# Slot attention and mixture of experts: sums of the attention weights made and inverted on 77 partitions

### Which function is being tuned?

```python
for _ in range(3):
    sn = rmsnorm(slots, slot_norm_w)
    scores = einsum('bkd,bmd->bkm', sn @ Wq.T, k_proj) * D ** -0.5
    attn = softmax(scores, axis=-2)                       # over the 512 slots k
    attn = attn / (sum(attn, axis=-1, keepdims=True) + 1e-6)   # over the 77 rows m
    updates = einsum('bkm,bmd->bkd', attn, v_proj)
    slots = gru_cell(updates, slots, ...)
```

### What was edited?

The 77 reciprocals of the row sums get a further row: partitions 64 to 95 of `rsum` are set to the epsilon ahead and rows 0 to 76 are overwritten, and row 77 of `work` slots 4 and 5 is set to 1. One fp32 matmul with the reciprocals as stationary operand, repeated over 77 columns, then gives sum + epsilon on all 77 partitions in SUMB, and one reciprocal on VectorE inverts the 77x512 numbers in place. The four column sums, their add, reciprocal and split, and the spread of the sums by selectors go. The split of the RMS factors moves from VectorE to GpSimd, and the high part of the expert weights from VectorE to ScalarE.

```diff
 # GpSimd
-                    pool.wait_ge(sum_spread, k + 1)
+                    pool.wait_ge(rms_copied, k + 2)
...
-                    nc.gpsimd.tensor_tensor(fac[:, 0:NT], stat[:, 0:NT], powers[:], ALU.pow).then_inc(rms_ready, 1)
+                    nc.gpsimd.tensor_tensor(fac[:], stat[:], powers[:], ALU.pow).then_inc(rms_ready, 1)
...
+                    nc.gpsimd.tensor_tensor(fac_hl[:, 0:NT], fac[:], units[:], ALU.mult).then_inc(fac_hi, 1)
+                    pool.wait_ge(fac_hi, k + 3)
+                    nc.gpsimd.tensor_tensor(fac_hl[:, NQ:NQ + NT], fac[:], fac_hl[:, 0:NT].bitcast(fp32),
+                                            ALU.subtract).then_inc(fac_split, 1)
 # ScalarE
                 fill()
+                if on(0, LAST):
...
+                    part = bass.ds(k * WPART, WPART)
+                    nc.scalar.activation(w_hi[:, part], w_ffn[:, part], ACT.Copy).then_inc(w_hi_ready, 1)
 # VectorE
-                    dve.wait_ge(sum_spread, k + 1)
+                    dve.wait_ge(sum_inverted, k + 1)
...
-                    nc.vector.tensor_scalar(w_hi[:, part], w_ffn[:, part], 1.0, None, ALU.mult).then_inc(w_hi_ready, 1)
...
                     dve.wait_ge(attn_summed, k + 2)
-                    nc.vector.tensor_scalar(stat[:, NT:NQ], SMALL[:, NT:NQ], SUM_EPS, None, ALU.add).then_inc(sum_arg, 1)
-                    dve.wait_ge(sum_arg, k + 2)
-                    nc.vector.reciprocal(fac[:, NT:NQ], stat[:, NT:NQ]).then_inc(sum_ready, 1)
...
-                    nc.vector.tensor_copy(fac_hl[:, 0:NQ], fac[:]).then_inc(fac_hi, 1)
-                    dve.wait_ge(fac_hi, k + 3)
-                    nc.vector.tensor_tensor(fac_hl[:, NQ:2 * NQ], fac[:], fac_hl[:, 0:NQ].bitcast(fp32),
-                                            ALU.subtract).then_inc(fac_split, 1)
+                    nc.vector.reciprocal(SUMB[0:M, :], SUMB[0:M, :]).then_inc(sum_inverted, 1)
 # TensorE
-                    for j in range(NT):
-                        last = nc.tensor.matmul(SMALL[:, NT + j:NT + j + 1], expo[:, p, j * P:(j + 1) * P],
-                                                rsum[:, p:p + 1], start=True, stop=True)
-                    last.then_inc(attn_summed, 1)
+                    nc.tensor.matmul(SUMB[0:M, :], rsum[0:M + 1, p:p + 1].broadcast_to([M + 1, M]),
+                                     work[0:M + 1, 4 + p, :], start=True, stop=True).then_inc(attn_summed, 1)
...
-                if on(-1, STEPS - 2):
-                    for j in range(NT):
-                        last = nc.tensor.matmul(SUMB[:, j * P:(j + 1) * P], sel[:, NT + j, :], fac_row[:],
-                                                start=True, stop=True)
-                    last.then_inc(sum_spread, 1)
```

### What does the profiler show before the change?

The page is one execution under the profiler, slowest core; times in us unless marked ns, Lnnn a source line. Parts: engine busy times, 40 slices in busy tenths (PEclk is TensorE's granted clock), DMA queues, the critical chain, the costliest instruction groups (busy, mean ns, idle before and its releaser), DMA issues.

```text
span 249.4 us, 3960 instructions
## 1 busy us (share of the span) xinstructions
PE 235.7 (94%) x1181; PEld 184.8 (74%) x1181; DVE 207.2 (83%) x499; ACT 168.5 (68%) x310; POOL 109.7 (44%) x95
## 2 busy tenths in 40 slices
PE   7998999999999999999899799999999999999993
PEld 5756788888888888868567666788677886778871
DVE  6578858888988888898999998898988889875561
ACT  4774387776877777676757556868568685687760
POOL 6535435355344554122056642354433544345640
PEclk9998899999999999999999999999999999999999
DMA  6950000000000000000000000010000100001001
GB/s 183 328 159 3 0 0 1 3 0 1 0 0 0 0 0 3 0 0 4 0 1 0 0 0 4 0 42 0 1 3 0 42 0 0 0 0 43 3 0 42
DMA packets 7934, 5.39 MB, mean 22 GB/s; under 512 B 435, under 2 KB 7407, under 8 KB 7919
## 3 DMA queue, kind: packets, MB, share of 16 engines
q1 hardware_dynamic: 6687, 4.62, 6.5%
q10 hardware_dynamic: 1232, 0.59, 0.9%
HBM read 4.16 MB, written 1.05 MB: 21 GB/s over the span
## 4 chain that ended last, share of the span: by engine, by line
PE 47%; DVE 19%; issue 18%; POOL 9%; ACT 3%; DVEq 0%; POOLq 0%; ACTq 0%
PE bank L948 11%; PE bank L949 10%; PE bank L950 10%; POOL g_lo L334 8%; DVE work L931 4%; PE bank L1026 3%; PE bank L1041 3%; PE bank L1067 2%; DVE xn_tok L577 2%; PE bank L1059 2%; POOL ln_r L273 2%; ACT g_hi L494 1%; DVE zd L625 1%; PE bank L956 1%; DVE g_lo L858 1%
## 5 line engine op out<-in xcount | busy, mean ns | idle before, releaser
L334 POOL TENSOR_TENSOR g_lo<-work,g_hi 128x512 fp32r<-128x512 f32 x40 | 52.5, 1316 | 66.3 <-ACT g_hi L494 66.1
L494 ACT ACTIVATE g_hi<-work 128x512 fp32r<-128x512 f32 x72 | 45.2, 628 | 24.9 <-DVE work L931 24.2
L931 DVE TENSOR_TENSOR work<-work,bank 128x512 f32<-128x512 f32 x64 | 43.4, 681 | 12.6 <-ACT work L518 12.1
L518 ACT ACTIVATE work<-bank 128x512 f32<-128x512 f32 x72 | 42.0, 588 | 7.6 <-PE bank L950 7.5
L948 PE MATMUL bank<-g_lo,w_hi 128*128 128x512 f32 x72 | 30.2, 420 | 4.2 <-POOL g_lo L334 1.6
L948 PE MATMUL bank<-in_lo,w_hi 128*128 128x512 f32 (+1 forms) x72 | 29.7, 412 | 0.0
L949 PE MATMUL bank<-in_hi,w_lo 128*128 128x512 f32 (+1 forms) x72 | 28.5, 395 | 0.0
L950 PE MATMUL bank<-in_hi,w_hi 128*128 128x512 f32 (+1 forms) x72 | 28.4, 395 | 0.0
L949 PE MATMUL bank<-g_hi,w_lo 128*128 128x512 f32 x72 | 28.4, 395 | 0.0
L950 PE MATMUL bank<-g_hi,w_hi 128*128 128x512 f32 x72 | 28.4, 394 | 0.0
L858 DVE TENSOR_TENSOR g_lo<-work,g_hi 128x512 fp32r<-128x512 f32 x32 | 22.4, 700 | 3.4 <-ACT g_hi L494 3.1
(11 more groups left out here) (154 smaller groups left out, 558.3 us busy)
## 6 DMA issues: line engine op xcount, KB each, us to landing
x_tok<-in_x_dram SPq DMA_DIRECT2D x4, 256.0 KB, 4.8
w_ffn<-in_L_ffn_Wu_dram SPq DMA_DIRECT2D x1, 1024.0 KB, 7.6
out_dram<-h_t SPq DMA_DIRECT2D x4, 256.0 KB, 2.3
w_ffn<-in_L_ffn_W_dram SPq DMA_DIRECT2D x2, 128.0 KB, 6.4
gru_nat<-in_L_xattn_gru_wih_dram ACTq DMA_DIRECT2D x1, 192.0 KB, 4.0
gru_nat<-in_L_xattn_gru_whh_dram ACTq DMA_DIRECT2D x1, 192.0 KB, 4.4
ctx_tok<-in_ctx_dram SPq DMA_DIRECT2D x1, 154.0 KB
wk_nat<-in_L_xattn_Wk_dram ACTq DMA_DIRECT2D x1, 64.0 KB, 3.0
```

The lines of the kernel that those rows point to most:

```text
L334: nc.gpsimd.tensor_tensor(g_lo[:, f % HLR, :], gc[:, f % GR, :], g_hi[:, f % HLR, :].bitcast(fp32), ALU.subtract).then_inc(g_lo_ready, 1)
L494: nc.scalar.activation(g_hi[:, f % HLR, :], src[:, f % GR, :], ACT.Copy).then_inc(g_hi_ready, 1)
L518: nc.scalar.activation(g[:, f % GR, :], UP[f % UPR][:], ACT.Gelu).then_inc(gelu_done, 1)
L931: nc.vector.tensor_tensor(gc[:, f % GR, :], g[:, f % GR, :], CB[e % 2][:], ALU.mult).then_inc(scaled, 1)
```

### How fast was the old version?

| | before |
|---|---|
| median of 3 runs | 250.95 us (250.67 to 255.65) |
| profiled execution | 251.18 us, span 249.4 us |
| busy: PE, DVE, ACT, POOL | 94%, 83%, 68%, 44% of the span |
| busy from 33.3 to 102.0 us (68.70 us): PE, DVE, ACT, POOL | 68.70, 58.77, 51.32, 32.87 us |
| granted clock in that stretch | 1.00 |
| fac_hl copy L711 and subtraction L713, 128x8, mean | 172 and 167 ns |
| a VectorE instruction with 512 elements per partition, L609 | 677 ns |
| w_hi part L687, mean | 414 ns |
| fp32 matmul with 384 columns, L984, two records each | 486 ns a record |
| exponential L396, and its accumulator read | 816 and 187 ns |

### What was expected?

VectorE was to set the pace through its 3.4 us reciprocal: a step of 7.66 - 1.1 + 3.4 - 0.7 + 0.35 gives about 9.7 us, 2.1 us more; 12 x 2.1 = 25 us on 250.95 gives 276 us, range 266 to 287 us.

### What happened to the run time?

Slower: a run takes 12.1% more time than it did.

| | before | changed |
|---|---|---|
| median of 10 runs | 251.96 us (250.67 to 255.65) | 283.52 us (280.67 to 286.75) |
| ratio | | 1.121, 95% interval 1.1152 to 1.1268: slower |
| profiled execution | 251.18 us, span 249.4 us | 285.22 us, span 283.5 us |
| granted TensorE clock, mean of the span | 0.991 | 0.939 |

The kernel before has ten runs here, the three of the page before among them.

What follows compares the result with a forecast made beforehand.

Steps and rivals of the forecast that it cites:

- the wait for the exponential: In each step, a new wait for the exponential that the weight copy used to cover, put at 0.35 us.
- TensorE's gain is lost: Per step TensorE gains some 0.3 us from removed products and spreads, but VectorE sets the pace, so it is lost.
- step term: Over the repeated steps, twelve reciprocals at 2.1 us more per step each, 25 us in all.

### Why was the prediction right, and where its sum was off?

**Main cause: right.** The forecast was 276 us, slower, because a reciprocal of 512 elements per partition would take 3.4 us on VectorE. It took 3.36 us, where other VectorE instructions of that width take about 0.68 us. With a multiplication in its place (the sums are then not inverted), same bank, width and position and all else of the change kept, the kernel took 252.56 us instead of 283.52 us, against 251.96 us before. So the loss is the one instruction's extra 2.67 us, of which 2.25 us reach each step at full clock (9.64 against 7.39 us), and the lower TensorE clock that came with it. Added alone to the kernel before, where nothing read its result, the same reciprocal gave 303.85 us.

**The price: right, and how it could be read beforehand.** One element had taken 159 ns and four 178 ns, 6.3 ns for each further element. With 256 elements the instruction took 1762 ns and with 512 it took 3362 ns, 6.25 ns per element. A multiplication took 696 ns for 512 elements, and a multiply and add 156 ns for four, 1.06 ns per element. The Trainium skill, "VectorE: DVE Perf Modes", section "First, the fixed hardware budget", says that the reciprocal is an iterative divide with a repeat count of 8; the slope here, some six times that of a plain instruction, fits an iteration, though eight times the per-element price isn't what it shows.

**The step at full clock: right in size, its limit less simple.** The forecast was 9.7 us per step in place of 7.66 us, set by VectorE. Steps at a granted clock of 1.00 took 9.55 and 9.64 us. VectorE was busy for 9.0 us of them; 0.31 us of its idle time was the wait for the exponential, which the forecast had at 0.35 us. The chain that ended last was a ring through two engines: the reciprocal, the slot difference, the copy of the factor row, then 5.4 us of TensorE up to the next sum product. VectorE's own order was nearly as long: its last instruction ahead of the reciprocal at 98.31 us ended at 98.21 us, the sum product at 98.28 us. Which of the two sets the step wasn't separated. When half of the reciprocal was put behind the copy of the factor row, the step grew to 10.63 us at full clock and the kernel to 295.53 us; but a slot update then ran beside a GpSimd instruction and took 1.63 instead of 0.69 us, so VectorE's busy time rose by 0.9 us too.

**"TensorE's gain is lost": right in mechanism and size.** The gain forecast for TensorE was 0.3 us per step. With the multiplication a step took 7.39 to 7.45 us against 7.66 us, and TensorE was busy for all of it (62.00 us from 43.4 to 105.4 us).

**The missed term: TensorE's clock.** The forecast put the clock at nothing. With about 2 us of idle in each step in front of the factor spread, the granted clock from 52.9 to 134.5 us lay between 0.90 and 1.00 by step, and steps below 1.00 took up to 10.9 us while VectorE was still busy for 9.0 us. Ten overwritten matmuls in that gap, in nine of the steps, brought the clock to 1.00, these steps to 9.54 to 9.66 us, and the kernel to 278.22 us: 5.3 us of the 31.6 us by the medians, and 4.5 us in the steps of the two traces. The Trainium skill, "TensorE: Matmul & The Clock Gate", section "What's actually happening", says that the gate's default is throttled and that activity releases it; the trace agrees in kind, with matmuls of 512 columns 0.43 us apart in the slowed stretches and 0.23 us in the others.

**The second missed term: a collision at the start.** The forecast gave the start no cost but its reciprocal. There the change's small fills pushed a 1024-element copy on VectorE from 1.77 to 1.99 us, behind the start of a GpSimd fill at 1.93 us, and it took 2.75 us instead of 0.77 us. With the small fills moved behind the copy it took 0.77 us, the first weights instruction came at 27.72 instead of 30.97 us, and the kernel took 279.01 us, 4.5 us less by the medians and 3.2 us by the ratios. The Trainium skill, "SBUF — State Buffer", section "Who interferes with whom", says that a VectorE copy in a two-port mode and a GpSimd instruction exclude each other for the whole instruction. The trace agrees: the copy moved 1024 elements in 0.77 us when it went first, where other instructions took 0.68 us for 512, and when it took 3.65 us, it ended 0.5 us behind the last of three fills. The rule in the same section of the Trainium skill that whoever issues first gets the ports isn't seen in every execution: with the same recorded starts, 1.77 and 1.94 us, the copy took 0.77 us in one kernel and 3.88 us in another. What decides it stays open.

**How the sum came out.** The spans of the two traces differ by 34.1 us. Of these, the eleven steps at full clock are 20.5 us (105.1 us with TensorE's gap filled, 84.6 us before), their lower clock 7.5 us (3.0 us of it in the first step, which took 12.41 us at a granted clock of 0.74 and where no matmuls were added), and the collision 3.25 us. The reciprocal at the start is 1.3 us: with the same copy of 3.65 us, the first weights came at 31.50 us with the reciprocal and at 30.18 us with the multiplication. The remaining 1.5 us, 0.3 at the start and 1.2 behind the last step, weren't taken apart. The forecast's 25 us counted twelve reciprocals at 2.1 us, where the traces give 20.5 + 1.3 = 21.8 us, so its step term was 3.4 us too large and covered a part of two terms that it didn't have. That the result lay within the range to 287 us is in part luck.

### What carries over to other kernels?

Moving a reduction's inverse from a small tile to a broadcast one multiplies the elements: price it by two sizes of the same instruction in the trace, here 6.25 ns per element against 1.06 ns for a multiplication, and invert before spreading. Once an engine leaves TensorE idle in every step, add the clock to the sum (here 4.5 to 5.3 us), and look for the ring of waits that closes over a step, not only at the fullest engine. Small fills at a kernel's start are not free when they reorder a large VectorE copy and a GpSimd fill (here 3.25 us up to the first weights).

### What did the runs show of the hardware?

- Reciprocal on VectorE: 3362 ns for 77x512, 1762 ns for 77x256 in PSUM, 3342 ns from an SBUF source, 155 to 159 ns for 77x1.
- Filling TensorE's 2 us gap with overwritten matmuls raised the granted clock of the steps from 0.93 to 1.00 and made the kernel 5.3 us shorter (283.52 to 278.22 us).
- A 128x1024 copy on VectorE took 0.77, 2.75, 3.65 or 3.88 us, according to which of GpSimd's fills it ended behind: none, the second of three, or the third. A slot update with two SBUF inputs took 1.63 us beside a GpSimd subtraction and 0.69 us without; a slot difference took 0.99 us beside one, and 0.67 us without.
